# Routing, experts and combine of a graph layer: expert rows that carry their node's number, and a combine by diagonal matrices

### What is the reference?

```python
gate_logits = x @ gate_w + gate_b
topk_vals, topk_idx = jax.lax.top_k(gate_logits, K)          # K = 2 of E = 16
topk_w = jax.nn.softmax(topk_vals, axis=-1)
h = jax.nn.relu(jnp.einsum('bsh,ehf->bsef', x, w1) + b1)
expert_out = jnp.einsum('bsef,efh->bseh', h, w2) + b2
sel = jnp.take_along_axis(expert_out, topk_idx[:, :, :, None], axis=2)
moe = jnp.sum(topk_w[..., None] * sel, axis=2)
y = x + moe
mu = jnp.mean(y, axis=-1, keepdims=True)
var = jnp.var(y, axis=-1, keepdims=True)
return (y - mu) / jnp.sqrt(var + EPS) * gamma + beta
```

### What does the change do?

Rows of the table become 264 floats wide: 256 of z, then the number of the row of results that the node's copy is to land in. The node phase fills the ends of all regions' rows ahead of time with one store of blank rows (16 times 128 rows of 1056 bytes), and the update phase scatters its rows over them afterwards; it no longer stores z. The route phase goes; a short plan at the end of the update phase gives each of the 64 tiles its expert and first row. The expert phase loads each expert's weights when the phase starts, adds z and the expert's bias to the result on VectorE, and scatters the rows by indirect store to their node's place, first choices and second choices apart. The combine phase loads both results in the nodes' order by plain loads. ScalarE makes two diagonal matrices of the weights, TensorE multiplies and sums with them, and VectorE norms the sum straight from the PSUM bank in three passes.

```diff
+                nc.gpsimd.memset(blank[:, :, :], 0.0).then_inc(blank_made, 1)
                 for k in range(FB + 1):
                     nc.gpsimd.memset(c["acc"][:, k, :], 0.0).then_inc(acc_cleared, 1)
+                pool.wait_ge(blank_made, 1)
+                nc.gpsimd.iota(blank[:, :, D:D + 1], pattern=[[P, NE], [1, 1]], base=DUMP + MT * P, channel_multiplier=1,
+                               allow_small_or_imprecise_dtypes=True).then_inc(blank_made, 1)
                 pool.wait_ge(acc_cleared, FB + 1)
...
 
                 each_tile(sp, body)
+                sp.wait_ge(blank_made, 2)
+                sp.dma_start(bass.AP(tensor=d["rows"].tensor, offset=d["rows"].offset, ap=[[WR, P], [CAP * WR, NE], [1, WR]]), blank[:, :, :]).then_inc(blank_stored, 16)
                 store_qT(NT, NT // 2, 0, LAST)
+                sp.wait_ge(blank_stored, 16)
...
-                    sp.wait_ge(s["z_ready"], f + 1)
-                    sp.dma_start(d["z"][f * P:f * P + r, :], z[b][0:r, :]).then_inc(stored[b], 16)
                     sp.wait_ge(s["xr_ready"], f + 1)
                     sp.dma_start(d["xr"][f * P:f * P + r, :], xr[b][0:r, :]).then_inc(stored[b], 16)
 
...
-                    nc.scalar.activation(z[b][0:r, :], xr[b][0:r, :], ACT.Identity, bias=shift2[p][0:r, :], scale=rstd2[p][0:r, :]).then_inc(s["z_ready"], 1)
+                    nc.scalar.activation(z[b][0:r, :, 0:D], xr[b][0:r, :].unsqueeze(1).to_broadcast([r, 2, D]), ACT.Identity, bias=shift2[p][0:r, :], scale=rstd2[p][0:r, :]).then_inc(s["z_ready"], 1)
...
+                def make_plan():
+
+                    link = Chain(dve, s["plan_step"], 0, 22)
+                    link(nc.vector.scalar_tensor_tensor(tiles[:, :], fill_f[:, :], float(P - 1), first_row[:, :], ALU.add, ALU.subtract))
...
+                    link(nc.vector.tensor_tensor(c["spare"][:, :], spare_at[:, :], c["spare"][:, :], ALU.subtract))
+                    link.end()
...
                     b, r = e % KEEP, rows_of(e)
+                    if e >= KEEP:
+                        pool.wait_ge(placed[b], 32 * (e // KEEP))
+                    nc.gpsimd.iota(z[b][:, :, D:D + 1], pattern=[[NT * P, 2], [1, 1]], base=e * P, channel_multiplier=1,
+                                   allow_small_or_imprecise_dtypes=True).then_inc(s["ids_made"], 1)
+                    pool.wait_ge(s["ids_made"], e + 1)
                     pool.wait_ge(s["row_ready"], e + 1)
                     pool.wait_ge(s["z_ready"], e + 1)
                     for k in range(2):
                         nc.gpsimd.indirect_dma_start(
                             out=d["rows"][:, :], out_offset=bass.IndirectOffsetOnAxis(ap=row[b][0:r, k:k + 1].bitcast(U32), axis=0),
-                            in_=z[b][0:r, :], in_offset=None).then_inc(placed[b], 16)
+                            in_=z[b][0:r, k, :], in_offset=None).then_inc(placed[b], 16)
...
-def route_phase(nc, m, c, a, d, w):
-
...
-                for e in range(NE):
-                    nc.gpsimd.indirect_dma_start(
-                        out=d["rows"][:, :], out_offset=bass.IndirectOffsetOnAxis(ap=unfilled[:, e:e + 1].bitcast(U32), axis=0),
-                        in_=zeros[:, :], in_offset=None).then_inc(filled, 16)
-                pool.wait_ge(filled, 16 * NE)
...
+def load_expert(sp, a, w, e):
+
+    sp.dma_start(w["w1"][:, e, :, :], a["ew1"][e * D:(e + 1) * D, :].rearrange("(k f) n -> f k n", f=P)).then_inc(w["in"][e % AHEAD], 16)
+    sp.dma_start(w["w2"][:, e, :, :], a["ew2"][e * FE:(e + 1) * FE, :].rearrange("(k f) n -> f k n", f=P)).then_inc(w["in"][e % AHEAD], 16)
+    sp.dma_start(w["b2"][:, e, :], bass.AP(tensor=a["eb2"].tensor, offset=a["eb2"].offset + e * D, ap=[[0, P], [1, D]])).then_inc(w["in"][e % AHEAD], 16)
...
-                    if not isinstance(i, int) or i + 1 < MT // DEEP:
-
-                        load(t + DEEP, p)
+                    if known(t, 1) and known_before(t, MT - DEEP + 1):
+
+                        act.wait_ge(y_ready, t)
+                        load(t + DEEP - 1, (p - 1) % DEEP)
 
                 each(act, body)
...
             def _(dve):
                 def take(t, p, i):
                     dve.wait_ge(down_done, t + 1)
+                    dve.wait_ge(biased, t + 1)
                     if known(t, DEEP):
                         dve.wait_ge(y_out[p], 16 * i)
-                    nc.vector.tensor_copy(y[p][:, :], ps_y[p][:, :]).then_inc(y_ready, 1)
+                    nc.vector.tensor_tensor(to_row[p][:, :], z[p][:, D:D + 1], c["spare"][:, bass.ds(t, 1)], ALU.add)
+                    nc.vector.tensor_tensor(y[p][:, :], ps_y[p][:, :], z[p][:, 0:D], ALU.add).then_inc(y_ready, 1)
...
                     nc.vector.tensor_copy(zT[p][:, :, :], ps_t[p][:, :, :]).then_inc(zT_ready, 1)
-
-                place(0, 0)
-                copy_zT(0, 0)
+                    nc.vector.tensor_tensor(z[p][:, 0:D].unsqueeze(1), z[p][:, 0:D].unsqueeze(1), b2[:, bass.ds(e, 1), :], ALU.add)
+                    nc.vector.tensor_tensor(z[p][:, D:D + 1], z[p][:, D:D + 1], c["new"][:, bass.ds(t, 1)], ALU.mult).then_inc(biased, 1)
...
                     pool.wait_ge(y_ready, t + 1)
-                    pool.dma_start(d["outs"][bass.ds(t * P, P), :], y[p][:, :]).then_inc(y_out[p], 16)
+                    carry_wait(pool, c["carrier_pool"])
+                    nc.gpsimd.indirect_dma_start(
+                        out=d["outs"][:, :], out_offset=bass.IndirectOffsetOnAxis(ap=to_row[p][:, :].bitcast(U32), axis=0),
+                        in_=y[p][:, :], in_offset=None).then_inc(y_out[p], 16)
...
+PARTS = [(0, 1), (1, 2), (2, 4)] + [(t, min(t + 3, NT - 1)) for t in range(4, NT - 1, 3)] + [(NT - 1, NT)]
...
 def combine_phase(nc, m, c, a, d, out):
 
...
-                    for s in tiles:
-                        for k, to in enumerate((y1[2 * q + s], y2[2 * q + s])):
-                            nc.gpsimd.indirect_dma_start(
-                                out=to[0:r, :], out_offset=None, in_=d["outs"][:, :],
-                                in_offset=bass.IndirectOffsetOnAxis(ap=idx[q][0:r, k, s:s + 1].bitcast(U32), axis=0)).then_inc(got[q], 16)
-
...
+                by_tile = d["outs"][0:2 * NT * P, :].rearrange("(k t n) e -> n k t e", k=2, n=P)
+                for i, (t0, t1) in enumerate(PARTS):
+                    r = rows_of(t0)
+                    sp.dma_start(o[0:r, 0, t0:t1, :], by_tile[0:r, 0, t0:t1, :]).then_inc(o_in[i], 16)
+                    if i == 0:
+                        sp.dma_start(gamma_all[:, :], rows(a["ffn_gamma"], P, D)).then_inc(gamma_in, 16)
+                for t in range(NT):
+                    sp.wait_ge(res_ready, t + 1)
+                    for r0, r1 in row_parts(rows_of(t)):
+                        sp.dma_start(out[t * P + r0:t * P + r1, :], o[r0:r1, 0, t, :]).then_inc(stored, 16)
+                sp.wait_ge(stored, 16 * (NT + 1))
+
...
+                by_tile = d["outs"][0:2 * NT * P, :].rearrange("(k t n) e -> n k t e", k=2, n=P)
+                for i, (t0, t1) in enumerate(PARTS):
+                    r = rows_of(t0)
+                    act.dma_start(o[0:r, 1, t0:t1, :], by_tile[0:r, 1, t0:t1, :]).then_inc(o_in[i], 16)
+
+                def weigh(t):
+                    r = rows_of(t)
+                    if t >= RING:
+                        act.wait_ge(summed, t - RING + 1)
+                    for k in range(2):
+                        last = nc.scalar.activation(diag[t % RING][0:r, k, :], c["ident"][0:r, :], ACT.Copy, scale=mix[0:r, k, t:t + 1])
+                    last.then_inc(weighed, 1)
+
+                weigh(0)
+                for t in range(NT):
+                    r = rows_of(t)
+                    if t + 1 < NT:
+                        weigh(t + 1)
+                    act.wait_ge(var_ready, t + 1)
+                    nc.scalar.activation(rstd[0:r, t:t + 1], mv[0:r, t, 1:2], ACT.Sqrt, bias=c["eps"][0:r, :]).then_inc(std_ready, 1)
...
+                for t in range(NT):
+                    r = rows_of(t)
+                    pe.wait_ge(weighed, t + 1)
+                    pe.wait_ge(o_in[part_of(t)], 32)
+                    if t >= RING:
+                        pe.wait_ge(centred, t - RING + 1)
+                    for k in range(2):
+                        last = nc.tensor.matmul(ps_y[t % RING][0:r, :], diag[t % RING][0:r, k, 0:r], o[0:r, k, t, :], start=(k == 0), stop=(k == 1))
+                    last.then_inc(summed, 1)
...
-                        last = nc.vector.scalar_tensor_tensor(y[b][0:r, :], y2[b][0:r, :], mix[q][0:r, 1, s:s + 1], y[b][0:r, :], ALU.mult, ALU.add)
...
+                def invert(t):
+                    r = rows_of(t)
+                    dve.wait_ge(std_ready, t + 1)
+                    nc.vector.reciprocal(rstd[0:r, t:t + 1], rstd[0:r, t:t + 1]).then_inc(inv_ready, 1)
+
+                def centre(t):
+                    r = rows_of(t)
+                    dve.wait_ge(var_ready, t + 1)
```

(170 more changed lines are left out.)

344 lines of the change are left out of this document (87 added, 257 removed).

### What does the profiler show before the change?

The page is one execution under the profiler, slowest core; times in us unless marked ns, Lnnn a source line. Parts: engine busy times, 40 slices in busy tenths (PEclk is TensorE's granted clock), DMA queues, the critical chain, the costliest instruction groups (busy, mean ns, idle before and its releaser), DMA issues. The chain is left out here.

```text
span 1653.2 us, 28789 instructions
## 1 busy us (share of the span) xinstructions
PE 1473.4 (89%) x8270; PEld 886.2 (54%) x8271; DVE 1054.1 (64%) x2148; ACT 696.0 (42%) x1471; POOL 672.7 (41%) x698
## 2 busy tenths in 40 slices
PE   4999998799999999999969999999983299999686
PEld 3344443233333333333358788887862299999532
DVE  4777776366666666666658888888853544444266
ACT  0555555244444444444435555546531033333232
POOL 3333333677777777777600111010102312222275
PEclk9999998799999999999989999999996599999855
DMA  3233332888888888888687677676711586222244
GB/s 86 83 96 89 95 97 67 276 298 258 262 265 266 266 255 260 266 265 257 194 184 188 171 185 177 181 191 171 180 49 45 196 276 220 71 70 70 64 146 143
DMA packets 164107, 288.34 MB, mean 174 GB/s; under 512 B 34608, under 2 KB 109605, under 8 KB 164022
## 3 DMA queue, kind: packets, MB, share of 16 engines
q1 hardware_dynamic: 112166, 146.79, 31.7%
q0 software_dynamic: 42640, 132.14, 25.3%
q10 hardware_dynamic: 9216, 8.39, 1.7%
HBM read 241.52 MB, written 45.69 MB: 174 GB/s over the span
## 5 line engine op out<-in xcount | busy, mean ns | idle before, releaser
L842 POOL DMA_INDIRECT e_hid<-proj_kept,n_src x416 | 395.3, 950 | 142.0 <-issue 136.2
L857 PE MATMUL e_ps_h<-n_w1b,e_attr 128*128 128x512 f32 x832 | 394.0, 614 | 23.3 <-DVE e_hid L939 11.8
L939 DVE TENSOR_TENSOR e_hid<-e_ps_h,e_hid 128x1024 f32<-128x1024 f32 x207 | 252.4, 1224 | 153.2 <-PE e_ps_h L857 98.0
L971 ACT ACTIVATE e_hid<-e_hid 128x1024 f32<-128x1024 f32 x207 | 218.7, 1056 | 295.1 <-DVE e_hid L939 293.6
L857 PEld LDWEIGHTS e_ps_h<-n_w1b,e_attr 128*128 128x128 f32 x832 | 149.6, 191 | 270.3 <-issue 174.3
L1744 POOL DMA_INDIRECT rows_kept<-u_z,u_row x50 | 52.2, 1043 | 385.3 <-DVE u_row L1658 363.4
L2012 ACT ACTIVATE m_hT<-m_ps_h,w_b 128x128 f32<-128x128 f32 x256 | 73.1, 368 | 198.1 <-PE m_ps_h L1973 198.0
L2059 POOL DMA_DIRECT2D outs_kept<-m_y x64 | 49.6, 776 | 204.0 <-DVE m_y L2026 204.0
L1543 DVE TENSOR_TENSOR u_head_b<-u_head_a,u_head_b 128x2048 f32<-128x2048 f32 (+1 forms) x52 | 112.2, 2162 | 30.7 <-ACT u_head_b L1434 29.8
L1973 PEld LDWEIGHTS m_ps_h<-m_zT,m_w_tile 128*128 128x128 f32 x1024 | 125.8, 194 | 4.9 <-DVE m_zT L2040 1.7
L1973 PE MATMUL m_ps_h<-m_zT,m_w_tile 128*128 128x128 f32 x1024 | 126.4, 277 | 1.0 <-DVE m_zT L2040 1.0
(11 more groups left out here) (300 smaller groups left out, 2117.1 us busy)
## 6 DMA issues: line engine op xcount, KB each, us to landing
e_attr<-in_attrT SPq DMA_DIRECT2D x34, 768.0 KB, 6.1
u_head_b<-qT_kept SPq DMA_DIRECT2D x96, 256.0 KB, 5.1
w_w<-in_ew SPq DMA_DIRECT2D x32, 512.0 KB, 5.7
u_head_a<-qT_kept SPq DMA_DIRECT2D x96, 128.0 KB, 3.0
m_z<-rows_kept ACTq DMA_DIRECT2D x64, 128.0 KB, 2.1
outs_kept<-m_y POOLq DMA_DIRECT2D x64, 128.0 KB, 2.2
e_hid<-proj_kept,n_src POOLq DMA_INDIRECT x416, 4.1
proj_kept<-a_proj SPq DMA_DIRECT2D x24, 256.0 KB, 2.0
```

Of the source, the lines that this page charges most:

```text
L842: nc.gpsimd.indirect_dma_start(out=hid[slot][0:r, lane, :], out_offset=None, in_=d["proj"][:, :], in_offset=bass.IndirectOffsetOnAxis(ap=c ...
L857: last = nc.tensor.matmul(ps_h[j][0:r, lane % 2, :], attr[p][:, at:at + r], w1b[:, :], start=True, stop=True)
L939: last = nc.vector.tensor_tensor(hid[slot][:, 2 * j:2 * j + 2, :], ps_h[j][:, :, :], hid[slot][:, 2 * j:2 * j + 2, :], ALU.add)
L971: last = nc.scalar.activation(hid[slot][:, 2 * j:2 * j + 2, :], hid[slot][:, 2 * j:2 * j + 2, :], ACT.Relu)
```

### What were the times without the change?

| | us |
|---|---|
| median of 3 runs | 1657.86 |
| lowest, highest | 1655.15, 1659.51 |
| the profiled execution, its own time | 1654.84 |
| its span in the trace | 1653.2 |

### What did the forecast say?

The prediction took single chains, not a busy engine, to set the end where the change acts. Route -26, combine -28, plan and update's tail +4, weights +3 and blank rows +9 summed to -38 us: 1619 us, range 1602 to 1639.

### What happened to the run time?

New time over old: 0.9766, so faster.

The changed kernel takes 1616.86 us, median of 4 runs (1613.69 to 1620.17), against 1656.51 us of the kernel before (4 runs, 1652.59 to 1659.51): a ratio of 0.9766, 95% interval 0.9749 to 0.9783. That is 39.7 us less. The profiled execution took 1615.17 us and spans 1613.4 us, against 1653.2 us before.

What follows compares the result with a forecast made beforehand.

Steps and rivals of the forecast that it cites:

- Route: Route phase: the whole phase goes, with its barrier, for 26.3 us less.
- Combine: Combine phase: GpSimd's chain of gathers goes, leaving 61 us of 89 us, so 28 us less.
- VectorE would bind afterwards: Combine: VectorE sets the pace with 1.72 us of work a tile, about 1.9 with waits, 48 us for 25 tiles.
- the start: Combine, ahead of the first tile: about 9 us for eleven load issues on ScalarE and the first matrices.
- The blank rows: Node phase: storing 2.1 MB takes some 17 us by size, part beside the last node tile; 9 us more.
- Plan and update's tail: End of update: 22 linked VectorE operations, partly beside the last scatters, and a longer update tail add 4 us.
- Experts: Expert phase: the weights' first load now starts with the phase, adding 3 us; its tiles stay TensorE's.
- the added VectorE work: Expert phase: it fits into VectorE's idle time, so TensorE still sets the tiles; no time added.
- The way to end slower: Expert tiles: indirect store and two more VectorE passes add 0.7 us to each of 64, 45 us, giving 1664 us; slower 0.04.

### Why was the prediction right, and which of its terms were not?

The time fell from 1656.5 to 1616.9 us, and 1619 us was forecast; that the sum came out so close is luck. The expert phase cost 16 us more than forecast, and the blank rows, the plan and combine cost 9, 4 and 5 us less.

**The main cause.** The route phase and the chain of GpSimd's gathers in combine left the path. The route phase is gone: the experts' first load comes at 1280.41 us instead of 1306.10 us, 25.7 us earlier, as the plan's short VectorE operations (24, from 1265.39 to 1272.19 us) run beside the last scatters, where the route phase had a chain of zero stores on GpSimd and one of scans on VectorE from 1280.48 to 1304.96 us. And combine fell from 89.2 to 56.1 us: with the 50 gathers put back into the changed kernel it took 75.8 us, so plain loads of rows that already lie in the nodes' order are worth 19.7 us beside the changed norm. Of the other 13.4 us, the traces put 12.4 us on GpSimd too: its stretch of gathers took 76.4 us before and 64.0 us with the gathers put back, where it no longer copies weights and row numbers for each pair of tiles. With TensorE's weighing undone, VectorE weighing in SBUF, combine took 64.0 us, 8.0 us more than as changed. Neither the plain loads nor TensorE's weighing gives the 33 us alone.

**Route: 26 us forecast, 25.7 us measured.** Right, and the rows for it were the two phase starts in the trace of before.

**Combine: 28 us forecast, 33.1 us measured; right in kind, mis-sized in two steps that offset each other in part.** The forecast said that VectorE would bind afterwards, at 1.72 us of work and 1.9 us a tile. A tile takes 1.52 us, which is 25 x 0.38 = 9.5 us better, and VectorE is not what sets it. Its passes need 1.41 us where it waits for nothing: a record ends after the next one has begun, so the sum of five means overstates the work. What sets the 1.52 us is a loop that the forecast left out: from a tile's statistics over ScalarE's square root and the diagonal matrices behind it to TensorE's sum of the tile two further on it takes 3.04 us for two tiles. When ScalarE's loads were moved to SyncE, VectorE waited 0.20 us for that sum at every second tile, and two tiles still took 3.04 us. The other step was the start, 9 us by forecast and 14.9 us measured, for ScalarE's eleven loads alone took 11.92 us to issue. With ScalarE's loads moved to SyncE the first statistics came 4.8 us after the start and the kernel took 1608.6 us.

The Trainium skill, page "DMA: Bandwidth & Descriptors", section "Issuing engines are not separate DMA queues", says that issuing on several engines saves only the time the issuing takes, which is usually small. Here the rule's first half agrees: with the DMA engines full, they moved 350 to 360 GB/s with two engines issuing (1563 to 1575 us) and 351 GB/s with SyncE alone (1570 to 1576 us). Its second half does not: the time of issuing, on an engine whose next work the chain waited for, was 8 us of the kernel.

**The blank rows: 9 us forecast, none measured.** The step that failed was putting the store behind the node phase's arithmetic. It is issued 11 us ahead of that arithmetic's end, moves its 2.1 MB beside it, and VectorE's pause between the phases went from 4.76 to 4.90 us. A store's size says nothing until the trace shows what runs beside it.

**Plan and update's tail: 4 us forecast, none measured.** The next phase starts at 1280.41 us against 1280.43 us; the plan ends within a microsecond of the last scatter's issue.

**Experts: 3 us forecast, 19.0 us measured. This is the term that was wrong in kind.** The first weights cost 1.9 us (the first layer's first matmul comes 9.8 us after the phase's start instead of 7.9). The other 17 us come from a step that the prediction left out: z is now added to the result, so its buffer is held until the result is taken, and the load for the tile four further on waits for that; before, it was issued right behind the relu. The prediction saw the added VectorE work and asked only whether it fits into VectorE's idle time, which it does. In the trace the load for tile 4 is issued 4.1 us before its transpose is due, while such loads land in 5.4 us (median) as long as the weights stream and the DMA engines are 92% busy (1280 to 1366 us). Before, that load had 8.9 us. Later in the phase they land in 2.1 us and the tiles run at 3.73 us as before. With eight z buffers instead of four (and eight for the results, on which nothing had waited), the waits were gone, the stretch from the first matmul to the last store took 242.9 us instead of 259.0 us, and the kernel 1600.0 us.

The Trainium skill says on the same page, section "Queues, rings and completion order", that each DMA engine serves its queues in turn, a packet from one and then a packet from the next. The trace agrees as far as it goes: the loads of z, on ScalarE's queue, do not wait for the whole stream of weights on SyncE's, but take 5.4 instead of 2.1 us beside it.

**The way to end slower** that was named, the indirect store and the added passes lengthening each tile by 0.7 us, did not occur: with z loaded early enough, all 64 tiles with those stores and passes took 0.9 us more than before.

What stays open: the 1.7 us that the phases up to update took longer, and as much that update took less, were not followed up.

### What carries over to other kernels?

When an operation is added that reads a buffer late, count how long the buffer is now held and when its next load is issued, and compare that lead with the landing time in the busiest stretch, not with the mean; an engine with idle time is not enough. A transfer that runs beside arithmetic can be free, as the 2.1 MB store was here, so look at what ends last before pricing its bytes. An engine that shows hardly a wait need not be the limit: follow one turn of the chain through all engines first. Loads issued in a row belong on an engine that has nothing on the chain to do next.

### What did the runs show of the hardware?

GpSimd's issue of an indirect store takes longer when VectorE is already copying weights as it begins. The timeline of the changed kernel shows an issue that begins just ahead of a copy, one that begins behind a copy's start, and the last one, which has no copy beside it:

```profile
1517.93 0.97 POOL L2024 DMA_INDIRECT outs_kept<-m_y,m_to_row  x1 [2.44 <-DVE m_y L1981]
...
1517.97 0.69 DVE L1989 COPY m_w_tile<-w_w 128x1024 f32 x1 [0.83 <-issue]
...
1528.87 0.69 DVE L1989 COPY m_w_tile<-w_w 128x1024 f32 x1 [0.54 <-issue]
...
1529.12 1.29 POOL L2024 DMA_INDIRECT outs_kept<-m_y,m_to_row  x1 [2.33 <-DVE m_y L1981]
...
1549.20 0.97 POOL L2024 DMA_INDIRECT outs_kept<-m_y,m_to_row  x1 [0.76 <-DVE m_y L1981]
```

It is 0.97 us with the whole copy inside it, 1.29 us with a copy that began 0.25 us earlier, and 0.97 us without one. The 48 issues that begin while a copy runs take 1.12 to 1.37 us and end 0.84 to 0.86 us after the copy does; the 13 that begin ahead of it, and the three without one, take 0.97 us. The Trainium skill, page "DMA: Bandwidth & Descriptors", section "SWDGE vs HWDGE vs iDMA", says that GpSimd writes descriptors into SBUF, which VectorE can lock it out of in one of its faster modes. The trace agrees where the copy came first, up to 0.4 us; whether the copy ran in such a mode no run shows. It cost nothing, since GpSimd waits for VectorE's result ahead of each of these stores.

The issue time of plain loads was not constant: the first four of ScalarE's eleven took 0.36 to 0.50 us each, two later ones 2.11 and 4.29 us on the chain of waits, and the last 0.58 us. What held the two back is not shown.
